# The running sum of the gates: its carried row spread by DMA and added by GpSimd, in place of a last-row product

## The chip, the core and the metric

One Trainium2 chip, one core. The time is the device time of one execution in microseconds (us). The engines are TensorE (PE), VectorE (DVE), ScalarE (ACT), GpSimd (POOL) and SyncE (SP), which issues all DMA transfers here. Each engine works through its own list of instructions in order; they wait for one another by semaphores.

## What is computed

Two layers on x of shape (2, 1024, 256). In each layer the normed x goes through a sequence block and a feed-forward block, and both are added to x. The part that the change touches is in the second layer: 16 heads with 64 slots each, whose gates have a running sum over time.

```python
s = hs @ Ws1.T @ Ws2.T + bs2                   # (T, 16 heads x 64)
s = jnp.clip(s, -CLAMP, CLAMP).reshape(B, T, H, M).transpose(0, 2, 1, 3)
z = jax.lax.cumlogsumexp(s, axis=2)
es = jnp.exp(s)
enz = jnp.exp(-z)                              # = 1 / running sum of es over time
A = jnp.where(mask, jnp.einsum('bhtd,bhjd->bhtj', q, k) * scale, 0.0)
ok = enz * jnp.einsum('bhtj,bhjm->bhtm', A, es)
qv = jax.nn.softmax(ok, axis=-1)
W2 = jnp.where(mask, jnp.einsum('bhtm,bhjm->bhtj', qv * enz, es), 0.0)
o = jnp.einsum('bhtj,bhjd->bhtd', W2, v)
```

The rest of that block is rope on q and k, the norm and gate of o, and the output product. The first layer's feed-forward needs the 102nd largest of 1024 values of each row, which DVE finds by 13 rounds of MAX8 and MATCH_REPLACE. The second layer's feed-forward is two products with a SiLU between them and one product back.

## The kernel before

A prologue of about 190 us does the norms, the first layer's recurrence and the tables of weights. Then 16 tiles of 128 time steps follow (eight for each sequence), each in four steps g = 0 to 3 of four heads (one group). Tile 0 and the last two tiles are written out; tiles 1 to 13 run in a loop on each engine. The order of the work is written out by hand: every engine has a function `step(i, g)` (DVE's at L1253, ScalarE's at L906, TensorE's at L628, GpSimd's at L1464, SyncE's at L459), and each step mixes work of several ages: `now` is group g, `nxt` is the next group (its projections, rope and gates), `prv` and `prv2` the groups one and two back (second product, output). The first layer's feed-forward for tiles i+1 and i+2 (the `l0_` functions) is spread over the same steps: top-k on DVE (L1011, L1014), its products on TensorE at the end of step 1.

The running sum of a group is 128 rows (time) by 256 columns (4 heads x 64). TensorE makes it with two products into bank 3 (L643, L644; the profile shows them at the helper L483): `tri` (a triangle of ones) by `es` sums inside the tile, and `last_row` (a matrix that is zero but for its row 127) by the group's columns of `csum` adds the last row of the tile before to every row. ScalarE copies the result to `csum` (L916, shown at the helper L820, semaphore c_cs), and DVE takes its reciprocal into `enz` (L1302, 1.74 us). `enz` is read by DVE at L1316 (scores times enz) and by GpSimd at L1485 (pr = softmax numerators times enz). At the start of a sequence DVE sets `s_qk` and `csum` to zero (`renew`, semaphore reset_qk).

What stands around these in one step:
- TensorE: L635 transposes q and k into banks 0 and 1, then the two products of the running sum, L652 transposes pr of the group before, L657 transposes es, then the wait for c_qkT (L659) and further on the products of q and k (p_a). In step 0 the feed-forward's down and gate products come between, in step 3 its up products; both need c_qkT's wait to have passed.
- ScalarE: `sg` of this group (L974, which waits for GpSimd's L1492 of the step before), two copies qkT (L913, L914), the copy of the running sum, then pT and esT.
- DVE: the masks L1291 and L1295, the reciprocal L1302, two steps of top-k, rope (L1244, L1245), then the sums and scores L1312 to L1333.
- GpSimd: rope's second half (L1477, L1478) after DVE's rope and p_su, in step 2 the norm of the next tile (L1418 to L1425), pr (L1485), o times sg (L1492) and two small ones (L1497, L1499). In step 1 it first splits xnT into three parts (`l0_parts`).
- SyncE: in step 0 the load of x_in, in step 1 the store of a finished tile, in step 2 the load of xy_in. DVE reads x_in at L990 in step 0.

Of the kernel before, what the change touches and what calls it, by code (L numbers as in the profile page):

```python
# [16 lines left out]
F32 = mybir.dt.float32  # L17
# [3 lines left out]
ALU = mybir.AluOpType  # L21
# [25 lines left out]
LUT_AT = (0, KD * INTER, 2 * KD * INTER)  # L47
LUT_END = LUT_AT[2] + KI * D
ARENA = 12544
MISC = 11  # L50
Y_STEPS = 4
N_SOFT = 4
N_TOP = 2 * ROUNDS
# [17 lines left out]
def reached(eng, sem, tile, per_tile, nth):  # L71

    value = tile * per_tile + nth
    if isinstance(value, int) and value <= 0:
        return
    eng.wait_ge(sem, value)
# [17 lines left out]
def build(nc, a, out):  # L94
    with ExitStack() as ctx:
        def sb(name, shape, dt=F32):
            return ctx.enter_context(nc.sbuf_tensor(name, shape, dt))

        def sem(name):
            return ctx.enter_context(nc.semaphore(name))  # L100
# [18 lines left out]
        b_syn = sb("b_syn", [P, NSYN])  # L119
        rows = sb("rows", [P, 3, D])  # L120
        tri = sb("tri", [P, P])
        last_row = sb("last_row", [P, P])
        ident = sb("ident", [P, P])
        ident_b = sb("ident_b", [P, P], BF16)
        cols = sb("cols", [P, 6, KD])
# [6 lines left out]

        s_qk = sb("s_qk", [P, HEADS * M])
        s_v = sb("s_v", [P, HEADS // 2, DK])
        csum = sb("csum", [P, HEADS * M])


        zbuf = sb("zbuf", [P, 2, NSYN])
# [25 lines left out]
        def cut(words):  # L164
# [58 lines left out]
                 arena[:, 4096:4096 + KI * D // 2].bitcast(BF16)]  # L223
        hot = arena[:, ARENA - KI * D:ARENA].bitcast(BF16).rearrange("p (s n) -> p s n", s=2)
        diag = [x.bitcast(BF16).rearrange("p (k n) -> p k n", k=LUT)
                for x in (s_qk[:, :], s_v[:, :, :].rearrange("p h n -> p (h n)"), csum[:, :])]
        lut = rope_now[:, 0:48].rearrange("p (s k) -> p s k", s=3)
        lut_b = rope_now[:, 48:72].bitcast(BF16).rearrange("p (s k) -> p s k", s=3)
        syn_raw = zbuf[:, :, :].rearrange("p a n -> p (a n)").rearrange("p (k n) -> p k n", k=KD)
        tern_tmp = arena[:, 4096:6144]  # L230

        xy_dram = nc.dram_tensor("xy_scratch", (TILES * P, D), F32, kind="Internal").ap()


# [87 lines left out]
        c_qkT = sem("c_qkT")  # L322
        p_cs = sem("p_cs")
        c_cs = sem("c_cs")
        v_enz = sem("v_enz")
        p_esT = sem("p_esT")
        c_esT = sem("c_esT")
# [51 lines left out]
        def parts(i, g):  # L379


            if not isinstance(i, int):
                return (True,) * 6
            n, end = GROUPS * i + g, GROUPS * TILES
            return 0 <= n < end, n + 1 < end, 0 < n <= end, 1 < n <= end + 1, i + 1 < TILES, i + 2 < TILES
# [3 lines left out]
        def _(sp):  # L389
# [29 lines left out]
            for dst, src in (  # L419
                (b_syn[:], a["b_syn"].to_broadcast([P, NSYN])),  # L420
                (rows[:, 0, :], a["b_out"].to_broadcast([P, D])), (rows[:, 1, :], a["gamma"].to_broadcast([P, D])),
                (rows[:, 2, :], a["beta"].to_broadcast([P, D])), (gnorm[:], a["gnorm"]),
                (tri[:], a["tri"]), (last_row[:], a["last_row"]),
                (rope_tab[:], a["rope"].rearrange("(t p) n -> p t n", p=P)),
                (ws1[:], a["ws1T"].rearrange("(k p) n -> p k n", p=P)),
                (ws2[0:16, :], a["ws2T"]), (ws2[16:17, :], a["bs2"]),
            ):
                sp.dma_start(dst, src).then_inc(ld_misc, 16)
# [29 lines left out]

            def step(i, g):  # L459
                now, nxt, prv, prv2, tile1, tile2 = parts(i, g)  # L460
                if g == 0 and tile2:
                    reached(sp, st_out, i - 1, 16, 0)
                    apart(sp)
                    load_x(i + 2)
                if g == 1 and has_before(i):
                    reached(sp, v_fin, i, 1, 0)
                    sp.dma_start(out[bass.ds((i - 1) * P, P), :], o_fin[:]).then_inc(st_out, 16)
                if g == 2 and tile2:
                    load_xy(i + 2)
# [5 lines left out]
            load_xy(1)  # L475
            tiles(sp, step)
            sp.wait_ge(st_out, 16 * TILES)


        @block.tensor  # L480
        def _(pe):
# [146 lines left out]
            def step(i, g):  # L628
                now, nxt, prv, prv2, tile1, tile2 = parts(i, g)
                n1, p1, p2 = (g + 1) % GROUPS, (g - 1) % GROUPS, (g - 2) % GROUPS  # L630
                if now:

                    unit(pe, g_rope, i, g, 2, 2)
                    for h in range(2 * GH):
                        ins = pe.transpose(bank[:, h // GH, (h % GH) * P:(h % GH + 1) * P], qk[:, h * P:(h + 1) * P], ident[:])  # L635
                    ins.then_inc(p_qkT, 1)

                    unit(pe, c_es, i, g)
                    if g == 0:
                        reached(pe, reset_qk, i, 2, 2)  # L640
                    if g == 2 and tile1:
                        reached(pe, z_v, i + 1, VZ, 1)
                    mm(bank[:, 3, 0:256], tri[:], es[:, g % 2, :], True, False)  # L643
                    mm(bank[:, 3, 0:256], last_row[:], csum[:, g * 256:(g + 1) * 256], False, True).then_inc(p_cs, 1)  # L644
                if prv:

                    unit(pe, v_soft, i, g - 1, N_SOFT, N_SOFT)
# [76 lines left out]
                if now:  # L724

                    unit(pe, v_a, i, g)
                    unit(pe, v_su, i, g - GROUPS)
                    for h in range(GH):
                        s = (GH * g + h) * M
                        mm(bank[:, 4, h * M:(h + 1) * M], am[:, h * P:(h + 1) * P], es[:, g % 2, h * M:(h + 1) * M], True, False)  # L730
                        ins = mm(bank[:, 4, h * M:(h + 1) * M], qkT[:, h * P:(h + 1) * P], s_qk[:, s:s + M], False, True)
                    ins.then_inc(p_ok, 1)

                    unit(pe, c_esT, i, g)
                    unit(pe, v_w2, i, g - 1)
# [82 lines left out]
        def _(act):  # L818
# [87 lines left out]
            def step(i, g):  # L906
                now, nxt, prv, prv2, tile1, tile2 = parts(i, g)
                p1 = (g - 1) % GROUPS
                if now:

                    unit(act, p_qkT, i, g)
                    unit(act, p_ok, i, g - 1)
                    copy(qkT[:, 0:512], bank[:, 0, :]).then_inc(c_qkT, 1)  # L913
                    copy(qkT[:, 512:1024], bank[:, 1, :]).then_inc(c_qkT, 1)  # L914
                    unit(act, p_cs, i, g)
                    copy(csum[:, g * 256:(g + 1) * 256], bank[:, 3, 0:256]).then_inc(c_cs, 1)  # L916
                if prv:
                    unit(act, p_pT, i, g - 1)
                    unit(act, p_o, i, g - 2)
# [63 lines left out]
        def _(dve):  # L983
# [269 lines left out]
            def step(i, g):  # L1253
# [43 lines left out]
                if g == 3 and tile1:  # L1297
                    x_low(i + 1)
                if now:
                    unit(dve, c_cs, i, g)  # L1300
                    unit(dve, v_soft, i, g - 1, N_SOFT, N_SOFT)
                    dve.reciprocal(enz, csum[:, g * 256:(g + 1) * 256]).then_inc(v_enz, 1)  # L1302
                if g >= 0:
                    some(2)
                if nxt:
# [12 lines left out]
                    dve.tensor_reduce(small[:, 0, :], heads(ox, M), AX.X, ALU.min).then_inc(v_soft, 1)  # L1318
                if g == 3 and tile1:
                    reached(dve, p_ok, i, GROUPS, GROUPS)  # L1320
                    reached(dve, c_cs, i, GROUPS, GROUPS)
                    renew(i + 1, [s_qk[:], csum[:]], reset_qk)
                if g == 2 and tile1:
                    l0_norm(i + 1, 1)
                if prv:
# [41 lines left out]
                    l0_norm(i + 1, 3)  # L1367
                if g == -1:
                    dve.wait_ge(t_hot, 3 * LUT)
                    renew(0, [s_qk[:], csum[:]], reset_qk)  # L1370
                some(len(top))

            step(0, -1)
# [4 lines left out]
        def _(pool):  # L1378
# [84 lines left out]

            def step(i, g):  # L1464
                now, nxt, prv, prv2, tile1, tile2 = parts(i, g)
                if g == 3 and tile1:
                    unit(pool, v_rope, i, g, 2, 2)
                    apart(pool)
                    rope_rows(i + 1)
# [97 lines left out]
```

## Time and profile before

| | us |
|---|---|
| median of 3 runs (1621.6 to 1623.01) | 1622.21 |
| the profiled execution | 1622.38 |
| its span, from the first to the last instruction | 1620.3 |
| PE busy | 1508.9 (93%) |
| DVE busy | 1348.9 (83%) |
| ACT busy | 570.2 (35%) |
| POOL busy | 551.7 (34%) |

The busy time of an engine is the sum of its instructions; a wait isn't in it. The page also cuts the span into 40 equal slices. Each digit below is the granted TensorE clock in a slice, in tenths of full speed (9 is 90% or more):

```profile
span 1620.3 us, 28840 instructions
...
PEclk9999799999999999999999999999999999999998
```

The clock is lower in one slice, at 162 to 203 us, where the tiles begin. The tiles of the loop repeat each other to a few hundredths of a microsecond: 88.73 us each, with steps of 24.17, 25.12, 17.04 and 22.40 us (from one L635 to the next). A row of a timeline gives the start and the length of an instruction or of a run of like ones, with the idle time of its engine before it and what ended it.

### The profile page before, as it was taken

The page shows a single profiled execution, that of the slowest core. Times are in us where ns is not written, and L with a number is a line of the kernel's source. Part 1 is how long each engine was busy: PE and PEld are TensorE (multiplying, and loading weights), DVE is VectorE, ACT ScalarE, POOL GpSimd, SP SyncE. Part 2 cuts the span into 40 slices and gives each one's busy share as a digit, 9 for nine tenths or more (in the row PEclk, how much of TensorE's full clock was granted, in tenths as well). Part 3 has the DMA queues.
Part 4 walks back from the last instruction along what each step waited for, and adds up shares of the span by engine and source line. Part 5 has one row for each costly group of instructions (what it writes and reads, how often), then busy time and mean ns, then how long its engine had stood idle before and what let it go on. Part 6 is the DMA issues. An engine that isn't in the chain of part 4 may idle for free.

```text
span 1620.3 us, 28840 instructions
## 1 busy us (share of the span) xinstructions
PE 1508.9 (93%) x9731; PEld 1078.8 (67%) x9756; DVE 1348.9 (83%) x1978; ACT 570.2 (35%) x1852; POOL 551.7 (34%) x622
## 2 busy tenths in 40 slices
PE   3889689999999999999999999999999999999997
PEld 1444357777777767776777767777767767677775
DVE  7889888989797988889897989888897979797553
ACT  2134523333333233333233332333333343323342
POOL 3103434333433243433334332434333343423231
PEclk9999799999999999999999999999999999999998
DMA  8040000000000000000000000000000000000000
GB/s 309 33 159 27 7 1 8 4 8 0 10 0 6 4 3 6 3 6 3 6 0 10 0 10 0 3 6 3 6 3 6 0 10 0 6 1 4 1 4 4
DMA packets 20303, 27.69 MB, mean 17 GB/s; under 512 B 2277, under 2 KB 18329, under 8 KB 19242
## 3 DMA queue, kind: packets, MB, share of 16 engines
q1 hardware_dynamic: 20266, 27.20, 4.9%
q8 instruction: 23, 0.38, 0.1%
q14 instruction: 14, 0.11, 0.0%
HBM read 23.00 MB, written 4.19 MB: 17 GB/s over the span
## 4 chain that ended last, share of the span: by engine, by line
PE 56%; DVE 20%; issue 10%; ACT 7%; POOL 5%; DVEq 1%; DMA 0%; POOLq 0%; ACTq 0%; SPq 0%
PE bank L483 51%; ACT arena L820 3%; DVE arena L1302 3%; DVE zbuf L1011 3%; DVE arena L1245 2%; PE bank L683 2%; DVE top L1014 2%; DVE zbuf L1022 1%; DVE arena L1244 1%; POOL arena L1478 1%; POOL arena L1492 1%; ACT arena L960 1%; PE bank L507 1%; ACT arena L955 1%; DVE w_f L1074 1%
## 5 line engine op out<-in xcount | busy, mean ns | idle before, releaser
L820 ACT ACTIVATE arena<-bank 128x512 f32<-128x512 f32 (+2 forms) x400 | 205.8, 555 | 815.9 <-PE bank L483 524.3
L483 PE MATMUL bank<-arena 128*128 128x128 f32 (+3 forms) x3072 | 385.5, 282 | 12.6 <-DVE s_qk L1312 7.0
L483 PEld LDWEIGHTS bank<-arena 128*128 128x128 f32 (+2 forms) x3072 | 324.7, 181 | 65.8 <-issue 32.1
L483 PE MATMUL bank<-w_f,x_f 128*128 128x512 f16 x1536 | 358.8, 384 | 3.4 <-DVE arena L1279 3.1
L1477 POOL TENSOR_TENSOR arena<-arena 128x512 f32<-128x512 f32 x64 | 81.3, 1270 | 761.4 <-DVE arena L1245 551.5
L1014 DVE MAX8 top<-zbuf 128x8 f32<-128x1024 f32 x208 | 253.9, 1221 | 18.1 <-DVE zbuf L1011 9.7
L483 PEld LDWEIGHTS bank<-w_f,x_f 128*128 128x128 f16 x1536 | 143.5, 99 | 182.4 <-issue 20.6
L1011 DVE MATCH_REPLACE8 zbuf<-top,zbuf 128x1024 f32<-128x1024 f32 x192 | 231.3, 1204 | 0.0
L483 PE MATMUL bank<-wo,arena 128*128 128x256 f32 x512 | 127.9, 393 | 3.7 <-ACT arena L820 0.7
L1302 DVE RECIPROCAL arena<-csum 128x256 f32<-128x256 f32 x64 | 111.3, 1738 | 0.0
L483 PE MATMUL bank<-xT,w_lut 128*128 128x128 f32 (+1 forms) x768 | 99.4, 283 | 12.4 <-ACT arena L820 12.4
L483 PEld LDWEIGHTS bank<-wo,arena 128*128 128x128 f32 x512 | 93.1, 192 | 23.4 <-ACT arena L820 13.1
L483 PEld LDWEIGHTS bank<-xT,w_lut 128*128 128x128 f32 (+1 forms) x768 | 87.5, 183 | 25.0 <-ACT arena L820 16.2
L483 PE MATMUL bank<-s_qk,arena 128*128 128x64 f32 x512 | 99.1, 275 | 0.0
L1492 POOL TENSOR_TENSOR arena<-arena 128x512 f32<-128x512 f32 x64 | 94.2, 1471 | 9.3 <-ACT arena L820 9.3
L955 ACT ACTIVATE arena<-arena,small 128x64 f32<-128x64 f32 x256 | 85.5, 337 | 28.5 <-DVE small L1318 28.4
L1351 DVE TENSOR_TENSOR arena<-arena,small 128x256 f32<-128x256 f32 x64 | 80.1, 1252 | 13.3 <-POOL arena L1485 12.3
L1244 DVE TENSOR_TENSOR arena<-bank,rope_now 128x1024 f32<-128x1024 f32 x64 | 77.4, 1209 | 12.8 <-PE bank L483 10.5
L1478 POOL TENSOR_TENSOR arena<-arena 128x512 f32<-128x512 f32 x64 | 82.2, 1285 | 0.0
L483 PEld LDWEIGHTS bank<-s_qk,arena 128*128 128x128 f32 x512 | 77.9, 192 | 0.0
L1245 DVE TENSOR_TENSOR arena<-bank,rope_now 128x1024 f32<-128x1024 f32 x64 | 77.7, 1214 | 0.0
L960 ACT ACTIVATE arena<-arena 128x128 f32<-128x128 f32 x256 | 75.0, 295 | 0.0
(180 smaller groups left out, 2301.6 us busy)
## 6 DMA issues: line engine op xcount, KB each, us to landing
wo<-in_u SPq DMA_DIRECT2D x4, 512.0 KB, 5.5
x_in<-in_u SPq DMA_DIRECT2D x16, 128.0 KB, 2.0
w_f<-in_wqT SPq DMA_DIRECT2D x2, 1024.0 KB, 6.2
w_f<-in_wvT SPq DMA_DIRECT2D x2, 1024.0 KB, 5.8
xy_scratch<-wo SPq DMA_DIRECT2D x4, 512.0 KB, 10.2
wo<-in_woT SPq DMA_DIRECT2D x1, 2048.0 KB, 9.3
xy_in<-xy_scratch SPq DMA_DIRECT2D x16, 128.0 KB, 2.0
result<-x_in SPq DMA_DIRECT2D x16, 128.0 KB, 1.7
```

The source lines that it names most:

```text
L483: return pe.matmul(o, lhsT, rhs, start=start, stop=stop)
L820: return act.activation(o, i_, ACT.Copy, scale=scale)
L955: act.activation(x, x, ACT.Exp, bias=small[:, 0, h:h + 1], scale=-1.0, accum_out=small[:, 1, h:h + 1]).then_inc(c_soft, 1)
L960: act.activation(am[:, w * P:(w + 1) * P], o_sb[:, w * P:(w + 1) * P], ACT.Square, accum_out=small[:, 4, w:w + 1]).then_inc(c_o, 1)
L1011: dve.match_replace(out=zw, in_to_replace=top8[:, r % 2, :], in_values=src, imm_value=LOW).then_inc(z_top, 1)
L1014: dve.max(out=top8[:, r % 2, :], in_=src).then_inc(z_top, 1)
L1244: tt(t1.rearrange("p (h a m) -> p h a m", a=2, m=64), v, cos, ALU.mult).then_inc(v_rope, 1)
L1245: tt(t2.rearrange("p (h a m) -> p h a m", a=2, m=64), v[:, :, ::-1, :], sin, ALU.mult).then_inc(v_rope, 1)
L1302: dve.reciprocal(enz, csum[:, g * 256:(g + 1) * 256]).then_inc(v_enz, 1)
L1477: tt(half(qk, 0), half(t1, 0), half(t2, 0), ALU.subtract).then_inc(g_rope, 1)
L1478: tt(half(qk, 1), half(t1, 1), half(t2, 1), ALU.add).then_inc(g_rope, 1)
L1492: tt(to, o, sg[:, (g - 1) % 2, :].rearrange("p (q b n) -> p b q n", b=2, q=2), ALU.mult).then_inc(g_osg, 1)
```

## The change

The product with `last_row` is dropped. ScalarE now copies the sum inside the tile straight into `enz`, after waiting for GpSimd's last reading of it (g_pr of the group before). GpSimd adds `carry`, a tensor that holds the last row of the tile before in all 128 partitions. SyncE stores row 127 of the result to a scratch tensor in memory (1 KB, st_row) and, when this has landed, loads it back to all 128 partitions as the group's `carry` for the next tile (ld_carry). DVE waits for st_row instead of c_cs and takes the reciprocal in place. The wait for reset_qk moves from ahead of the running sum to the products that read `s_qk`, and to GpSimd's addition. At the end of each tile DVE waits for the four carry loads before it may zero `carry`.

```diff
@@ sync @@
             def step(i, g):
                 now, nxt, prv, prv2, tile1, tile2 = parts(i, g)
+                if now:
+                    unit(sp, g_cs, i, g)
+                    sp.dma_start(carry_dram[g:g + 1, :], enz[P - 1:P, :]).then_inc(st_row, 16)
+                    unit(sp, st_row, i, g, 16, 16)
+                    sp.dma_start(carry[:, g * 256:(g + 1) * 256], carry_dram[g:g + 1, :].to_broadcast([P, 256])).then_inc(ld_carry[g], 16)
                 if g == 0 and tile2:
@@ tensor @@
                     unit(pe, c_es, i, g)
-                    if g == 0:
-                        reached(pe, reset_qk, i, 2, 2)
                     if g == 2 and tile1:
                         reached(pe, z_v, i + 1, VZ, 1)
-                    mm(bank[:, 3, 0:256], tri[:], es[:, g % 2, :], True, False)
-                    mm(bank[:, 3, 0:256], last_row[:], csum[:, g * 256:(g + 1) * 256], False, True).then_inc(p_cs, 1)
+                    mm(bank[:, 3, 0:256], tri[:], es[:, g % 2, :], True, True).then_inc(p_cs, 1)
...
                     unit(pe, v_su, i, g - GROUPS)
+                    if g == 0:
+                        reached(pe, reset_qk, i, 2, 2)
                     for h in range(GH):
@@ scalar @@
                     unit(act, p_cs, i, g)
-                    copy(csum[:, g * 256:(g + 1) * 256], bank[:, 3, 0:256]).then_inc(c_cs, 1)
+                    unit(act, g_pr, i, g - 1)
+                    copy(enz, bank[:, 3, 0:256]).then_inc(c_cs, 1)
@@ vector @@
                 if now:
-                    unit(dve, c_cs, i, g)
+                    unit(dve, st_row, i, g, 16, 16)
                     unit(dve, v_soft, i, g - 1, N_SOFT, N_SOFT)
-                    dve.reciprocal(enz, csum[:, g * 256:(g + 1) * 256]).then_inc(v_enz, 1)
+                    dve.reciprocal(enz, enz).then_inc(v_enz, 1)
...
-                    reached(dve, c_cs, i, GROUPS, GROUPS)
-                    renew(i + 1, [s_qk[:], csum[:]], reset_qk)
+                    for n in range(GROUPS):
+                        reached(dve, ld_carry[n], i, 16, 16)
+                    renew(i + 1, [s_qk[:], carry[:]], reset_qk)
@@ gpsimd @@
                 now, nxt, prv, prv2, tile1, tile2 = parts(i, g)
+                if now:
+                    unit(pool, c_cs, i, g)
+                    if g == 0:
+                        reached(pool, reset_qk, i, 2, 2)
+                    reached(pool, ld_carry[g], i, 16, 0)
+                    tt(enz, enz, carry[:, g * 256:(g + 1) * 256], ALU.add).then_inc(g_cs, 1)
                 if g == 3 and tile1:
```

The `last_row` constant and its 64 KB load go too (MISC falls from 11 to 10), and `csum` becomes `carry`, of the same size.

## Rows read from the trace of the kernel before

**Rows 1.** The page, part 1: busy time of each engine (share) and instructions.

```profile
PE 1508.9 (93%) x9731; PEld 1078.8 (67%) x9756; DVE 1348.9 (83%) x1978; ACT 570.2 (35%) x1852; POOL 551.7 (34%) x622
```

**Rows 2.** Busy by stretch, tile 9: us, PE, PEld, DVE, ACT, POOL, PEclk, DMA share.

```profile
1040.88:1057.92 17.04, 17.00 (x119) 12.63 (x118) 13.87 (x23) 6.01 (x24) 5.56 (x8) 1.00 0.00 0
...
sum 88.73, PE 86.00 PEld 63.36 DVE 76.75 ACT 31.74 POOL 32.35; mean PE 21.50 PEld 15.84 DVE 19.19 ACT 7.94 POOL 8.09
```

**Rows 3.** Chain that ended last, tile 9, step 2: start us, us, what.

```profile
1045.99 1.74 DVE arena L1302
...
1051.42 1.14 DVE arena L1245
...
1058.57 1.24 POOL arena L1492
```

**Rows 4.** Timeline of TensorE, tile 9: start us, us, instruction [idle before <-releaser].

```profile
1018.75 1.13 PE L483 MATMUL bank<-arena 128*128 128x128 f32 x8 [0.33 <-ACT arena L820]
...
1042.19 0.59 PE L483 MATMUL bank<-csum,last_row 128*128 128x256 f32 x2
...
1042.84 0.38 PE L657 MATMUL bank<-ident,arena 128*128 128x128 f32 x2
1043.10 1.16 PE L483 MATMUL bank<-arena 128*128 128x128 f32 x8
...
1061.60 3.07 PE L483 MATMUL bank<-xT,w_lut 128*128 128x128 f32 x24 [0.81 <-ACT arena L820]
```

**Rows 5.** Timeline of ScalarE, tile 9: copies of qkT and of the running sum.

```profile
993.90 0.40 ACT L820 ACTIVATE csum<-bank 128x256 f32<-128x256 f32 x1
...
1018.49 0.41 ACT L820 ACTIVATE csum<-bank 128x256 f32<-128x256 f32 x1
...
1041.96 1.09 ACT L820 ACTIVATE arena<-bank 128x512 f32<-128x512 f32 x2 [5.31 <-PE bank L635]
1042.93 0.39 ACT L820 ACTIVATE csum<-bank 128x256 f32<-128x256 f32 x1
...
1061.43 0.40 ACT L820 ACTIVATE csum<-bank 128x256 f32<-128x256 f32 x1
```

**Rows 6.** Timeline of DVE, tile 9: L990 and the reciprocals of steps 1 and 3.

```profile
1002.72 0.40 DVE L990 TENSOR_SCALAR xn<-x_in,mean,rstd 128x256 f32<-128x256 f32 x1
...
1022.87 1.74 DVE L1302 RECIPROCAL arena<-csum 128x256 f32<-128x256 f32 x1
...
1068.67 1.74 DVE L1302 RECIPROCAL arena<-csum 128x256 f32<-128x256 f32 x1
```

**Rows 7.** Timeline of GpSimd, tile 9.

```profile
1018.57 1.17 POOL L1398 TENSOR_TENSOR xnT<-xnT,x_part 128x256 f32<-128x256 f32 x1 [0.18 <-POOL x_part L1396]
...
1052.71 1.27 POOL L1477 TENSOR_TENSOR arena<-arena 128x512 f32<-128x512 f32 x1 [9.26 <-PE bank L483]
...
1057.15 0.73 POOL L1425 TENSOR_TENSOR x<-norm,xy_in 128x256 f32 x1 [0.38 <-POOL norm L1420]
...
1062.06 0.73 POOL L1404 TENSOR_TENSOR xn_b<-xn,rows 128x256 f32<-128x256 f32 x1
```

**Rows 8.** Timeline of SyncE's queue, tile 9: the load of xy_in.

```profile
1057.90 0.33 SPq L416 DMA_DIRECT2D xy_in<-xy_scratch  x1
```

**Rows 9.** The page, parts 3 and 6: queue totals; issues, KB, us to landing.

```profile
q1 hardware_dynamic: 20266, 27.20, 4.9%
...
x_in<-in_u SPq DMA_DIRECT2D x16, 128.0 KB, 2.0
```

**Rows 10.** View of the output tensor: time from issue to landing.

```profile
DMA to landing us min/median/max: 1.7/1.7/2.3
```

**Rows 11.** Timeline of DVE, tile 14, step 2: the first rope product.

```profile
1492.45 1.23 DVE L1244 TENSOR_TENSOR arena<-bank,rope_now 128x1024 f32<-128x1024 f32 x1 [2.27 <-PE bank L483]
```

**Rows 12.** Timeline of TensorE, tile 0: the first running sum.

```profile
195.16 1.19 PE L483 MATMUL bank<-arena,tri 128*128 128x256 f32 x2 [2.07 <-DVE csum L1225]
```

**Rows 13.** Busy by stretch, tile 0, columns as in rows 2.

```profile
206.00:208.00 2.00, 2.00 (x8) 0.78 (x7) 2.00 (x2) 0.00 (x0) 0.00 (x0) 0.76 0.00 0
```

More of the change, by code:

```diff
@@ L49 @@
 ARENA = 12544
-MISC = 11
+MISC = 10
 Y_STEPS = 4
@@ L121, in build @@
         tri = sb("tri", [P, P])
-        last_row = sb("last_row", [P, P])
         ident = sb("ident", [P, P])
@@ L134, in build @@
         s_v = sb("s_v", [P, HEADS // 2, DK])
-        csum = sb("csum", [P, HEADS * M])
+        carry = sb("carry", [P, HEADS * M])
         zbuf = sb("zbuf", [P, 2, NSYN])
@@ L225, in build @@
         diag = [x.bitcast(BF16).rearrange("p (k n) -> p k n", k=LUT)
-                for x in (s_qk[:, :], s_v[:, :, :].rearrange("p h n -> p (h n)"), csum[:, :])]
+                for x in (s_qk[:, :], s_v[:, :, :].rearrange("p h n -> p (h n)"), carry[:, :])]
         lut = rope_now[:, 0:48].rearrange("p (s k) -> p s k", s=3)
@@ L230, in build @@
         tern_tmp = arena[:, 4096:6144]
+        carry_dram = nc.dram_tensor("carry_scratch", (GROUPS, GH * M), F32, kind="Internal").ap()
         xy_dram = nc.dram_tensor("xy_scratch", (TILES * P, D), F32, kind="Internal").ap()
@@ L324, in build @@
         c_cs = sem("c_cs")
+        g_cs = sem("g_cs")
+        st_row = sem("st_row")
+        ld_carry = [sem(f"ld_carry{n}") for n in range(GROUPS)]
         v_enz = sem("v_enz")
@@ L422, in _ @@
                 (rows[:, 2, :], a["beta"].to_broadcast([P, D])), (gnorm[:], a["gnorm"]),
-                (tri[:], a["tri"]), (last_row[:], a["last_row"]),
+                (tri[:], a["tri"]),
                 (rope_tab[:], a["rope"].rearrange("(t p) n -> p t n", p=P)),
@@ L477, in _ @@
             sp.wait_ge(st_out, 16 * TILES)
+            for g in range(GROUPS):
+                sp.wait_ge(ld_carry[g], 16 * TILES)
         @block.tensor
@@ L1369, in step @@
                     dve.wait_ge(t_hot, 3 * LUT)
-                    renew(0, [s_qk[:], csum[:]], reset_qk)
+                    renew(0, [s_qk[:], carry[:]], reset_qk)
                 some(len(top))
@@ L1527 @@
     tri = _np.triu(_np.ones((P, P), _np.float32))
-    last = _np.zeros((P, P), _np.float32)
-    last[P - 1] = 1.0
     arrays = {
@@ L1533 @@
         "tri": tri,
-        "last_row": last,
         "rope": _np.concatenate([_np.cos(ang), _np.sin(ang)], axis=1).astype(_np.float32),
```

## The prediction, made before the changed kernel was built or run

> **What bounds the kernel now.** I read the page first, then the busy time of each engine in the four steps of one tile of the loop (tile 9), then the chain of work that ended last in that tile, and then the timeline of each engine around the instructions that the change touches. The reader is to see four things.
>
> First, TensorE is busy for 93% of the span [rows 1], and in the loop for 86.00 of a tile's 88.73 us [rows 2]. Taken alone this says that every product removed shortens the kernel. It doesn't, because busy time says nothing of which wait ends last at one place.
>
> Second, the chain of one tile changes hands. In step g=2 (1040.88 to 1057.92, the shortest) it runs through DVE's reciprocal of the running sum at 1045.99, DVE's rope products that end at 1052.56, GpSimd's serial work up to 1059.81, and only then, over ScalarE's copies of qkT, reaches TensorE at 1061.60, which had stood idle for them (0.81 us) [rows 3, 4].
>
> Third, the last-row product is followed by pr and es transposes, and then by the products of q and k, which wait for c_qkT, ScalarE's two copies out of banks 0 and 1. Those copies don't depend on the running sum. In step 2 they end at 1041.96 + 1.09 = 1043.05 and the q-k products start at 1043.10 [rows 4, 5]. In step 1 they start after 0.33 us of idle time, in step 3 after 0.81, both released by ScalarE [rows 4]. Step 0 shows the same pattern, as do all sixteen tiles.
>
> Fourth, the copy of the running sum (c_cs) ends some time before DVE's reciprocal of it starts, as DVE has other things to do first. That spare time is what the change spends: in step 1 from 1018.49 + 0.41 = 1018.90 to 1022.87, 3.97 us; in step 2 from 1042.93 + 0.39 = 1043.32 to 1045.99, 2.67 us; in step 3 from 1061.43 + 0.40 = 1061.83 to 1068.67, 6.84 us [rows 3, 5, 6]. In step 0 the copy ends at 994.30, and DVE is at L990 only at 1002.72, ahead of the reciprocal: over 8 us [rows 5, 6].
>
> **The removed product.** It starts at 1042.19 and the L652 and L657 transposes (0.22 us each, start to start) follow it, the second at 1042.84: so the product takes 1042.84 - 0.22 - 1042.19 = 0.43 us of TensorE [rows 4]. 64 of them are 27.5 us of busy time. Of this I count nothing as gained. In steps 0, 1 and 3 TensorE already waits for ScalarE behind it, so 0.43 us of work becomes 0.43 us more of idle time. In step 2 the q-k products start 0.05 us after the end of the copies, which is as soon as a copy can release them. What hides the whole gain is c_qkT; were that cover gone in step 2 alone, 16 x 0.43 = 6.9 us would come back. The load of the 64 KB constant lies far ahead of its use: nothing.
>
> **The new path from the sum to the reciprocal.** Now ScalarE copies into enz, GpSimd adds carry (L1485's shape), SyncE stores row 127 to memory, and DVE must wait until that store has landed (st_row), as its reciprocal overwrites enz in place. From the end of ScalarE's copy:
> - ScalarE has one wait more (g_pr of the step before). In step 2 that product was finished in step 1, long ago, so it passes: between 0 and 0.1 us, I take 0.05.
> - GpSimd wakes on c_cs and passes a second wait. The nearest row is its rope subtraction, which starts at 1052.71 after DVE's end at 1052.56: 0.15 us [rows 3, 7].
> - The addition, 128x256 f32: 0.73 us, as L1425 [rows 7]. When DVE holds two operands in SBUF, the like operation L1398 took 1.17 us [rows 7]; that is the upper bound. In step 2 DVE reads PSUM at this time, so 0.73.
> - GpSimd to SyncE's issue: L1425 ends at 1057.15 + 0.73 = 1057.88 and the load behind it is issued at 1057.90: 0.02 us [rows 7, 8].
> - The store itself, 1 KB from one partition. No such transfer is in the trace. The stores of 128 KB land after 1.7 us, at most 2.3; the loads after 2.0 [rows 9, 10]. From below: the queue's 20266 packets took 4.9% of 16 engines' span, 0.049 x 16 x 1620.3 / 20266 = 0.063 us each, and a 128-row store has eight on each engine, so one row saves at most 7 x 0.063 = 0.4 us: 1.3. Range 1.3 to 2.3, and I take 1.7, since it is a store and nearest to that row.
> - DVE wakes and passes one more wait: 0.15, as GpSimd above.
>
> The sum is 0.05 + 0.15 + 0.73 + 0.02 + 1.7 + 0.15 = 2.80 us; with the ends of the store 2.4 to 3.4. Against the spare times: steps 0, 1 and 3 (over 8, 3.97, 6.84) cover it, with GpSimd's slower addition too (3.24 in step 1). In step 3 GpSimd is first busy with L1404 until 1062.79, 0.96 us past the copy [rows 7]; that is covered too. Step 2 has 2.67, and is 0.13 us late.
>
> The Trainium skill, DMA: Bandwidth & Descriptors, section "Anatomy of one DMA", says that a transfer has a fixed cost of about 2.0 us, mostly the receipt of the write, whatever its size, and heaviest towards HBM. By that figure, an estimate, the path would be 3.1 us. The trace's 1.7 us for a 128 KB store is below it.
>
> **What the lateness costs.** DVE's reciprocal in step 2 heads the chain [rows 3]: behind it on DVE are a MAX8, a MATCH_REPLACE, and the two rope products, and GpSimd waits for them. GpSimd's work is serial up to L1492, and ScalarE and TensorE wait for that [rows 3, 4]. TensorE can't make up for it, as it is idle at the end of the chain. So the 0.13 us is paid in full in tiles 0 to 13: 14 x 0.13 = 1.8 us. In tile 14, without top-k of a later tile, DVE waits 2.27 us for TensorE ahead of rope and hides it [rows 11]; tile 15 likewise.
>
> **What moves.** GpSimd's wait for c_cs stands ahead of its whole step: l0_parts in step 1, l0_norm in step 2, rope_rows in step 3. Each shifts by under 2 us, and they are read 5 us or more later (l0_parts by l0_z behind the top-k, rope_rows by DVE's next rope): nothing. On SyncE two transfers and a wait on st_row come ahead of each step's loads. The load of x_in was issued right after that of xy_in at 1057.90; now it waits for step 0's store, which lands about 2.7 us after 994.30 + 88.73 = 1083.03. It is issued near 1086.1 and lands near 1088.1 (2.0 [rows 9]), and L990 reads it at 1002.72 + 88.73 = 1091.45: 3 us spare, and past that each us of delay costs one per tile. The carry loads (about 2 us) have a whole tile; DVE's four waits for them at the tile's end follow 6 us after the last store. Nothing. TensorE's wait for reset_qk moves behind its first products: at the start it waited 2.07 us for it [rows 12], during a stretch that DVE's top-k fills anyway. What may change there is the clock: the granted clock between 206 and 208 us was 0.76, i.e. in part at the lower of the two levels (1.2 GHz, not 2.4) [rows 13]. A different pattern of idle time before it could give or cost some 2 us once; I take 0.
>
> **Sum.** 0 (product) + 1.8 (step 2) + 0 = 1.8 us. The profiled execution took 1622.38 us (span 1620.3), the runs' median is 1622.21, 0.17 less. So 1624.2 against the former and 1624.0 against the median. A measurement of this kernel can tell about 0.2% (3.2 us) from no change, so this counts as no change.
>
> **Rivals.**
> - Slower: the store lands like the loads, 2.0 us or more, or a wake-up is dearer. With 2.0 the path is 3.10, step 2 is 0.43 late and 14 x 0.43 = 6.0 us: 1628.2. With 2.3: 0.73 x 14 = 10.2, 1632.4. It decides above 0.2% from 0.23 us of lateness in step 2, a path of 2.90. For it: 1.7 is a median of a store in a quiet queue, and the change adds a transfer behind each. Against it: the payload is 128 times smaller. The page's fixed cost of 2.0 is the same case. Chance 0.33.
> - Faster: the removed product is on TensorE's path. In step 2 alone 6.9 us less: 1615.3; in all steps 27.5 less: 1594.7. For it: 93% busy, and no idle time shown in step 2 at that place. Against: the copies end 0.05 us before. With a lucky clock at the start, chance 0.10.
> - The addition or the store is quicker than I take, so that the path is under 2.67: no cost at all, 1622.2. This lies within the forecast's no change.
>
> **How the numbers follow.** No change, with 0 to 0.23 us of lateness in step 2: 0.57. Slower 0.33, faster 0.10. The range from 1620.0 (no lateness, 2 us back at the start) to 1632.0 (store of 2.3 us) leaves out the product's gain and the worst store.
>
> **What would show it.** TensorE's busy time falls by some 27 us and the idle time ahead of the q-k products (released by ScalarE's copies) grows by about 0.43 us in each step, while the steps 0, 1 and 3 keep their lengths to 0.1 us. In step 2 DVE's reciprocal starts 2.7 to 2.9 us after ScalarE's copy, with idle time released by the store. The store's landing time settles the rest. I am wrong if steps 0, 1 or 3 change in length, if the q-k products start earlier after the L635 transposes, or if step 2's lateness shows up in the step behind it by more or less than its own size.

## The result, and the profile after

The changed kernel takes 1625.4 us, the kernel before 1621.64 us (medians of 20 runs each). The ratio is 1.0022, with a 95% interval from 1.0016 to 1.0029: slower by 3.6 us (the medians differ by 3.8), a little more than the 0.2% up to which the prediction called it no change; the interval reaches below 0.2% too.

The page of the changed kernel, part 1 (busy time of each engine):

```profile
PE 1482.6 (91%) x9628; PEld 1053.5 (65%) x9628; DVE 1354.6 (83%) x1978; ACT 568.7 (35%) x1852; POOL 592.2 (36%) x686
```

TensorE's busy time fell by 1508.9 - 1482.6 = 26.3 us, as the product is gone [rows 1], and yet the span grew from 1620.3 to 1622.8 us. GpSimd has 40 us more: its 64 additions take 54.7 us, and instructions that now stand behind an addition take 14 us less than before, above all the subtractions of `l0_parts` (L1398 before) and the copy of the rope rows, as will be seen. Of DVE, whose instructions are the same in number, the page shows 5.7 us more (1354.6). That is the first sign: no DVE instruction was added, so some of them take longer (L1060, 15 times by 0.41 us, is 6.2 us more; the rest nets out at 0.5 less).

The tiles tell more than the span, since the prologue differs from one execution to the next (1.6 us less in this one than in the kernel before's). From the first L635 transpose to the last one (L645 in the changed kernel) the kernel before takes 1388.41 us and the changed one 1392.02: 3.6 us, as much as the ratio. Behind the last transposes the changed execution takes 0.5 us more. By step, tile 9 of the changed kernel (stretch, us, busy time of PE, PEld, DVE, ACT, POOL, clock, DMA):

```profile
992.38:1016.56 24.18, 23.05 (x156) 17.21 (x155) 22.72 (x34) 7.69 (x29) 6.13 (x8) 1.00 0.05 11
1016.56:1041.69 25.13, 23.98 (x154) 17.14 (x153) 19.87 (x27) 9.98 (x31) 12.26 (x15) 1.00 0.03 10
1041.69:1058.73 17.04, 16.70 (x117) 12.26 (x116) 13.87 (x23) 5.90 (x24) 6.23 (x9) 1.00 0.03 8
1058.73:1081.37 22.64, 20.78 (x147) 15.28 (x146) 20.71 (x32) 8.09 (x29) 10.19 (x13) 1.00 0.06 12
sum 88.99, PE 84.50 PEld 61.89 DVE 77.18 ACT 31.66 POOL 34.80; mean PE 21.13 PEld 15.47 DVE 19.29 ACT 7.91 POOL 8.70
```

Steps 0, 1 and 2 have their old lengths (24.17, 25.12, 17.04). Step 3 has 22.64 instead of 22.40. In the loop's other tiles it is the same to 0.02 us (tile 8 has 0.34 us more in step 1 than its neighbours, in both kernels). So the loss is 0.24 us in 13 tiles, 0.46 in tile 0, 0 in tiles 14 and 15: 3.6 us.

### The profile page after: what moved, and what is told of

Same layout as the page of the kernel before. It is cut to its first block, busy times and chain, and to the rows that moved or that the text cites. A ratio compares the mean times of both kernels' runs of the same rounds, so it can differ in the third digit from the quotient of the medians.

```text
span 1622.8 us, 29162 instructions
## 1 busy us (share of the span) xinstructions
PE 1482.6 (91%) x9628; PEld 1053.5 (65%) x9628; DVE 1354.6 (83%) x1978; ACT 568.7 (35%) x1852; POOL 592.2 (36%) x686
## 4 chain that ended last, share of the span: by engine, by line
PE 59%; DVE 20%; issue 12%; ACT 6%; POOL 2%; DVEq 1%; DMA 0%; ACTq 0%; POOLq 0%; SPq 0%
PE bank L493 55%; DVE zbuf L1021 3%; ACT arena L829 3%; DVE zbuf L1032 1%; PE bank L690 1%; DVE top L1024 1%; DVE arena L1362 1%; PE bank L517 1%; DVE arena L1312 1%; DVE arena L1120 1%; DVE w_f L1084 1%; DVE arena L1296 1%; PE bank L645 1%; DVE arena L1255 1%; DVE arena L1301 1%
## 5 line engine op out<-in xcount | busy, mean ns | idle before, releaser
L829 ACT ACTIVATE arena<-bank 128x512 f32<-128x512 f32 (+2 forms) x464 | 215.0, 535 | 817.6 <-PE bank L493 524.3
L1312 DVE RECIPROCAL arena<-arena 128x256 f32<-128x256 f32 x64 | 111.3, 1739 | 0.0
L1482 POOL TENSOR_TENSOR arena<-arena,carry 128x256 f32<-128x256 f32 x64 | 54.7, 854 | 142.8 <-ACT arena L829 139.6
L1362 DVE TENSOR_TENSOR arena<-arena,small 128x256 f32<-128x256 f32 x64 | 79.8, 1247 | 13.3 <-POOL arena L1502 12.4
```

Of the source, the lines that this page charges most:

```text
L829: return act.activation(o, i_, ACT.Copy, scale=scale)
L1312: dve.reciprocal(enz, enz).then_inc(v_enz, 1)
L1362: tt(heads(pr, M), heads(pr, M), over(small[:, 2, :], M), ALU.mult).then_inc(v_soft, 1)
```

## Where the two traces differ

TensorE around the removed product, tile 9:

```profile
994.95 3.05 PE L493 MATMUL bank<-w_lut,arena 128*128 128x256 f32 x12 [0.66 <-ACT arena L829]
...
1018.59 0.41 PE L659 MATMUL bank<-ident,arena 128*128 128x128 f32 x2 [0.56 <-ACT xnT L829]
...
1043.90 1.16 PE L493 MATMUL bank<-arena 128*128 128x128 f32 x8 [0.30 <-ACT arena L829]
...
1060.94 0.44 PE L659 MATMUL bank<-ident,arena 128*128 128x128 f32 x2 [0.74 <-DVE arena L1362]
...
1062.41 3.06 PE L493 MATMUL bank<-xT,w_lut 128*128 128x128 f32 x24 [0.81 <-ACT arena L829]
...
1070.12 0.60 PE L493 MATMUL bank<-xT,ws 128*16 128x128 f32 x4 [0.19 <-DVE x_f L1189]
```

The same places of step 3 in the kernel before:

```profile
1060.13 0.44 PE L652 MATMUL bank<-ident,arena 128*128 128x128 f32 x2 [0.31 <-DVE arena L1351]
...
1069.05 0.61 PE L483 MATMUL bank<-xT,ws 128*16 128x128 f32 x4
```

The reader is to see that nothing starts earlier, and what hides the product in each step. In step 0 the down products wait 0.66 us for ScalarE's copies of qkT (c_qkT) instead of 0.23. In step 2 the q-k products now wait 0.30 us for them and start 1043.90 - 1041.69 = 2.21 us after the transposes (before: 1043.10 - 1040.88 = 2.22, [rows 2, 4]). In steps 1 and 3 another wait comes first, ahead of the transposes of pr right behind the product (L659, before L652): in step 1 for ScalarE's copy of xnT (0.56 us), in step 3 for DVE's L1362 (L1351 before), 0.74 us instead of 0.31. The wait for c_qkT behind it keeps its 0.81 us in step 3 [rows 4]. The last row of the changed kernel shows a new wait: for DVE's x_low (L1189, before L1179).

SyncE's queue, the store and the carry load of steps 2 and 3:

```profile
1044.96 0.24 SPq L466 DMA_DIRECT2D carry_scratch<-arena  x1
1046.06 0.33 SPq L468 DMA_DIRECT2D carry<-carry_scratch  x1
...
1064.77 0.23 SPq L466 DMA_DIRECT2D carry_scratch<-arena  x1
1065.88 0.32 SPq L468 DMA_DIRECT2D carry<-carry_scratch  x1
```

GpSimd, the additions of steps 2 and 3:

```profile
1044.21 0.72 POOL L1482 TENSOR_TENSOR arena<-arena,carry 128x256 f32<-128x256 f32 x1 [6.97 <-ACT arena L829]
...
1063.56 1.18 POOL L1482 TENSOR_TENSOR arena<-arena,carry 128x256 f32<-128x256 f32 x1
1064.69 0.35 POOL L1459 COPY rope_now<-rope_tab 128x128 f32 x1
```

The load is issued when the store has landed, 1.10 us after the store's issue (1.10 to 1.15 in all 64). I had taken 1.7, and 1.3 as the lower bound.

DVE, the reciprocal of step 2, and then the stretch of step 3 from L1373 to x_low:

```profile
1046.80 1.74 DVE L1312 RECIPROCAL arena<-arena 128x256 f32<-128x256 f32 x1
...
1063.32 0.83 DVE L1373 TENSOR_TENSOR arena<-arena,small 128x512 f32<-128x512 f32 x1
1064.08 0.81 DVE L1060 TENSOR_SCALAR norm<-x,mv,rs 128x256 f32 x1
...
1069.56 0.41 DVE L1189 SCALAR_TENSOR_TENSOR x_f<-bank,x_f 128x256 f16<-128x256 f32 x1
```

In step 2 the reciprocal starts 1046.80 - 1041.69 = 5.11 us after the transposes, exactly as before (1045.99 - 1040.88), 0.74 us after the store had landed. It isn't late. In step 3 the instruction that grew is L1060, which norms a row for the next tile: 0.81 us. The same stretch of the kernel before, where it is L1050, with L1362 ahead of it and x_low (L1179) behind:

```profile
1062.51 0.83 DVE L1362 TENSOR_TENSOR arena<-arena,small 128x512 f32<-128x512 f32 x1
1063.26 0.40 DVE L1050 TENSOR_SCALAR norm<-x,mv,rs 128x256 f32 x1
...
1068.34 0.41 DVE L1179 SCALAR_TENSOR_TENSOR x_f<-bank,x_f 128x256 f16<-128x256 f32 x1
```

It took 0.40 us. What stands beside it now is GpSimd's new addition, which runs from 1063.56 to 1064.74 and needs 1.18 us itself instead of 0.72. I read this so: the two engines delay each other, DVE's L1373 the addition at first, and then the addition L1060. Between there and x_low DVE has no idle time that could take it up (only 0.15 us ahead of a MAX8, for its own MATCH_REPLACE, in both kernels), so x_low ends 0.41 us later, counted from the transposes: 1069.97 - 1058.73 = 11.24 instead of 1068.75 - 1057.92 = 10.83. TensorE starts the next product 0.15 us after x_low's end (1070.12); before, it started 0.30 us after it (1069.05) and didn't wait. 0.15 us of spare time and 0.41 us of delay leave 0.26, and the step grew by 0.24. In tile 14 L1060 takes 0.81 us as well, but x_low of that tile has time to spare, and step 3 keeps its 22.01 us.

## The experiments

Theory A is that GpSimd's addition in step 3 and DVE's L1060 hold each other up where they reach SBUF, and TensorE waits for x_low. (The runs test who holds up whom; that SBUF is the place, none of them shows.) Theory B, from my prediction, is that the path over the store makes the reciprocal late. Runs e1, e2 and e4 tell them apart, e3 and e5 test two terms of my sum, e6 to e9 what covers the product. Each ratio is to the kernel before on the same chip, with its 95% interval.

**e1: the changed kernel, rope rows first.**

```diff
+                if g == 3 and tile1:
+                    unit(pool, v_rope, i, g, 2, 2)
+                    apart(pool)
+                    rope_rows(i + 1)
                 if now:
                     unit(pool, c_cs, i, g)
...
                     tt(enz, enz, carry[:, g * 256:(g + 1) * 256], ALU.add).then_inc(g_cs, 1)
-                if g == 3 and tile1:
-                    unit(pool, v_rope, i, g, 2, 2)
-                    apart(pool)
-                    rope_rows(i + 1)
```

> The changed kernel with one order turned round on GpSimd: in step 3 the copy of the rope rows goes ahead of the addition. Theory A (the two engines' access to SBUF): the change costs its 0.24 us per tile because GpSimd's addition in step 3 runs from 1063.56 to 1064.74 and holds up DVE's L1060 (0.81 us instead of 0.40), and TensorE waits for the x_low behind it. With the copy first, L1060 gets in ahead of the addition and takes 0.40 again, step 3 is back at 22.40 us (22.63 in the changed kernel) and the time is that of the kernel before: ratio 0.999 to 1.001. Theory B (the store's path to the reciprocal is late): the addition and the store are later still, step 3 stays at 22.6 or more, ratio 1.002 or more.

Measured: 1622.71 us, ratio 1.0002 (0.9993 to 1.0011). DVE in step 3 of tile 9:

```profile
1062.84 0.40 DVE L1060 TENSOR_SCALAR norm<-x,mv,rs 128x256 f32 x1
```

GpSimd in the same stretch:

```profile
1062.31 0.76 POOL L1459 COPY rope_now<-rope_tab 128x128 f32 x1
1063.03 0.80 POOL L1486 TENSOR_TENSOR arena<-arena,carry 128x256 f32<-128x256 f32 x1
```

L1060 is back at 0.40 us. The addition begins 0.21 us before L1060 ends, takes 0.80 us and ends beside a MATCH_REPLACE. By stretch, step 3 and the sum of the tile:

```profile
1057.49:1079.88 22.39, 20.72 (x147) 15.26 (x146) 20.31 (x32) 8.09 (x29) 10.22 (x13) 1.00 0.04 12
sum 88.74, PE 84.38 PEld 61.85 DVE 76.79 ACT 31.64 POOL 34.90; mean PE 21.10 PEld 15.46 DVE 19.20 ACT 7.91 POOL 8.72
```

One swap on GpSimd takes the whole loss away, though the addition and the store behind it come later than in the changed kernel. Theory B can't explain that.

**e2: the kernel before, with one addition more.**

```diff
+                if g == 3 and tile2:
+                    unit(pool, c_cs, i, g)
+                    reached(pool, z_xnb, i + 2, 1, 1)
+                    tt(xn_b[:], xn[:], rows[:, 0, :], ALU.add)
                 if g == 3 and tile1:
```

> The kernel before, unchanged but for one GpSimd addition of the same shape in step 3 (xn_b computed a second time, with the same values), behind a wait for c_cs, where the changed kernel has its addition. No DMA, no carry, the product stays. Theory A: this alone makes the loss. DVE's L1050 goes from 0.40 to about 0.8 us, step 3 from 22.40 to about 22.63, ratio 1.002. Theory B: no store, no lateness: step 3 stays at 22.40, ratio 1.000.

Measured: 1626.06 us, ratio 1.0020 (1.0011 to 1.0029). DVE's L1050 in step 3 of tile 9:

```profile
1064.63 0.81 DVE L1050 TENSOR_SCALAR norm<-x,mv,rs 128x256 f32 x1
```

GpSimd, with the added instruction (L1469):

```profile
1064.31 0.99 POOL L1469 TENSOR_TENSOR xn_b<-xn,rows 128x256 f32<-128x256 f32 x1
```

And step 3 and the sum of that tile:

```profile
1059.28:1081.92 22.64, 21.21 (x149) 15.63 (x148) 20.72 (x32) 8.09 (x29) 10.03 (x13) 1.00 0.04 12
sum 88.99, PE 86.04 PEld 63.37 DVE 77.17 ACT 31.75 POOL 32.95; mean PE 21.51 PEld 15.84 DVE 19.29 ACT 7.94 POOL 8.24
```

With the product still there, and no carry, no store and no wait on a store, one GpSimd instruction in this place makes the loss. It accounts for the changed kernel's to 0.02 us per tile.

**e3: the kernel before, without the product.**

```diff
-                    mm(bank[:, 3, 0:256], tri[:], es[:, g % 2, :], True, False)
-                    mm(bank[:, 3, 0:256], last_row[:], csum[:, g * 256:(g + 1) * 256], False, True).then_inc(p_cs, 1)
+                    mm(bank[:, 3, 0:256], tri[:], es[:, g % 2, :], True, True).then_inc(p_cs, 1)
```

> The kernel before without the last-row product, and nothing in its place (the running sum leaves out what earlier tiles carried). It measures what the product is worth. My prediction's step: nothing, since c_qkT ends the wait behind it in every step: steps stay at 24.17, 25.13, 17.04, 22.40 to 0.05 us, TensorE's busy time falls by about 26 us, ratio 0.998 to 1.001. Rival: the product is on TensorE's path, in step 2 alone (16 x 0.43 = 6.9 us, ratio 0.996) or in all steps (27.5 us, ratio 0.983).

Measured: 1623.14 us, ratio 0.9998 (0.9989 to 1.0007). Its page, part 1:

```profile
PE 1483.5 (91%) x9603; PEld 1054.2 (65%) x9628; DVE 1350.0 (83%) x1978; ACT 568.8 (35%) x1852; POOL 551.6 (34%) x622
```

And step 2 and the sum of tile 9:

```profile
1042.17:1059.21 17.04, 16.70 (x117) 12.26 (x116) 13.87 (x23) 5.90 (x24) 5.56 (x8) 1.00 0.00 0
...
sum 88.75, PE 84.40 PEld 61.85 DVE 76.78 ACT 31.64 POOL 32.37; mean PE 21.10 PEld 15.46 DVE 19.19 ACT 7.91 POOL 8.09
```

25.4 us of TensorE's busy time are gone, and the tile is what it was (88.73). The product was worth nothing, in any step. (In tile 0 this execution took 1.9 us more in step 0, 28.24 us: an execution's start varies by that much.)

**e4: the changed kernel, with the sum in ox.**

```diff
-                    copy(enz, bank[:, 3, 0:256]).then_inc(c_cs, 1)
+                    copy(ox, bank[:, 3, 0:256]).then_inc(c_cs, 1)
...
-                    unit(dve, st_row, i, g, 16, 16)
+                    unit(dve, g_cs, i, g)
                     unit(dve, v_soft, i, g - 1, N_SOFT, N_SOFT)
-                    dve.reciprocal(enz, enz).then_inc(v_enz, 1)
+                    dve.reciprocal(enz, ox).then_inc(v_enz, 1)
...
                     unit(dve, v_enz, i, g)
+                    unit(dve, st_row, i, g, 16, 16)
```

> The changed kernel with the sum kept in ox (free at that time) instead of enz: DVE's reciprocal reads it and writes enz, so that it waits for the addition alone, and the wait for the store moves to L1326, six us later. GpSimd's addition keeps its place. Theory A: no difference from the changed kernel, step 3 at 22.63, ratio 1.002. Theory B (the reciprocal waits for the store too long): the lateness goes, step 3 at 22.40, ratio 1.000.

Measured: 1626.76 us, ratio 1.0023 (1.0014 to 1.0032), and DVE's L1060 in tile 9 as in the changed kernel:

```profile
1064.30 0.81 DVE L1060 TENSOR_SCALAR norm<-x,mv,rs 128x256 f32 x1
```

Taking the store off the path to the reciprocal changes nothing: theory B falls for the kernel as it is.

**e5: the changed kernel with two stores.** It asks what the path costs once it is late.

```diff
-                    unit(sp, st_row, i, g, 16, 16)
+                    unit(sp, st_row, i, g, 16, 32)
+                    sp.dma_start(carry_dram[g:g + 1, :], enz[P - 1:P, :]).then_inc(st_row, 16)
+                    unit(sp, st_row, i, g, 32, 32)
...
-                    unit(dve, st_row, i, g, 16, 16)
+                    unit(dve, st_row, i, g, 32, 32)
```

> The changed kernel with row 127 stored twice, one after the other, and DVE's reciprocal waiting for the second: the path from the sum to the reciprocal grows by one store, 1.10 us by the distance between SyncE's two issues in the changed kernel. It tests the step of my prediction that prices a lateness. In the changed kernel's step 2 the store has landed by 1046.06 and the reciprocal starts at 1046.80, so there are 0.6 us to spare (steps 1 and 3 have 1.9 and more). 1.10 less 0.6 leaves DVE 0.5 us late in step 2, and if a lateness there is paid in full, it shows 0.5 us later at the end of the chain: step 2 stays at 17.04, step 3 goes from 22.63 to about 23.1, the tile from 88.97 to about 89.5, ratio to the kernel before 1.006 to 1.007. Rival: DVE makes up for it ahead of rope, as in tile 14, and the ratio stays at 1.002.

Measured: 1635.37 us, ratio 1.0090 (1.0075 to 1.0105), more than either expected. SyncE's queue in step 2 of tile 9, both stores and the load:

```profile
1052.17 0.24 SPq L466 DMA_DIRECT2D carry_scratch<-arena  x1
1053.28 0.24 SPq L468 DMA_DIRECT2D carry_scratch<-arena  x1
1054.39 0.34 SPq L470 DMA_DIRECT2D carry<-carry_scratch  x1
```

DVE's reciprocal of that step, released by the second store:

```profile
1054.40 1.75 DVE L1314 RECIPROCAL arena<-arena 128x256 f32<-128x256 f32 x1 [0.31 <-DMA carry_scratch<-arena]
```

DVE's L1364 (L1362 in the changed kernel) at the start of step 3, and TensorE's wait for x_low later in it:

```profile
1066.91 1.47 DVE L1364 TENSOR_TENSOR arena<-arena,small 128x256 f32<-128x256 f32 x1
...
1077.60 0.60 PE L495 MATMUL bank<-xT,ws 128*16 128x128 f32 x4 [0.18 <-DVE x_f L1191]
```

By stretch: steps 2 and 3 of tile 9, and then two stretches of tile 3:

```profile
1048.90:1065.94 17.04, 16.69 (x118) 12.26 (x116) 13.94 (x23) 5.90 (x24) 5.94 (x8) 1.00 0.03 8
1065.94:1088.86 22.92, 20.78 (x148) 15.28 (x147) 21.00 (x32) 8.09 (x29) 10.47 (x14) 1.00 0.04 12
531.00:533.00 2.00, 1.78 (x11) 1.79 (x12) 2.00 (x4) 0.99 (x4) 1.92 (x4) 0.71 0.00 0
533.00:535.00 2.00, 2.00 (x11) 2.00 (x10) 1.89 (x3) 0.00 (x0) 0.84 (x2) 0.50 0.00 1
```

Each store takes 1.11 us here, and DVE starts 0.01 us after the load's issue, so 1.1 us is the time from issue to DVE's start as well. The reciprocal starts 1054.40 - 1048.90 = 5.50 us after the transposes, 0.39 late. Step 2 keeps 17.04, and step 3 has 22.92, 0.28 more than the changed kernel. So of 0.39 us late, 0.28 arrive and 0.11 are made up. At GpSimd's rope, which waits for both DVE and TensorE's p_su (the row in [rows 7] names TensorE), there was a little to spare that I had put at zero: the rope now starts 0.30 us later, released by DVE. From there the chain of [rows 3] is 0.28 us late to its end, TensorE's products behind ScalarE's copies. But that is not what ends step 3 in this kernel, where TensorE waits for x_low at the end, by 0.18 us (0.19 in the changed kernel); the chain alone could have cost only the 0.09 us by which it passes that wait. DVE is 0.28 us late too, from L1364 on, which took 1.47 us instead of 1.23: it runs beside GpSimd's L1511, and that is 0.28 us later. So by the rows the lateness reaches x_low through the same kind of collision; this was not tested by itself. From the first to the last transposes this execution takes 9.8 us more than the changed kernel's (1401.85 against 1392.02). Of these, 4 us are this lateness over 14 tiles. Another 4 us come from tiles 3, 7 and 10, whose step 3 took 24.3 us instead of 22.9: in tile 3 the granted clock was 0.71 of full speed (both levels mixed) and then 0.50 (the lower of the two) from 531 to 535 us, after TensorE had stood idle for 1.03 and 0.81 us at the start of that step. In tiles 7 and 10 it fell at the same place of the step. The loop's other tiles have the same idle times (1.02 and 0.81 us in tile 9), and there the clock stayed at 1.00. The last 1.7 us are in steps 0 and 1 of tile 0. That the idle time brought the lower clock was not tested, and why three tiles in fourteen were struck stays open.

**e6: the kernel before, with ScalarE's Tanh behind the copies in steps 0 and 3.** In step 0 the first wait behind the product is for ScalarE's two copies, in step 3 it is the second; the copies stand behind the Tanh of the gates. Here and in e7 the Tanh is moved behind them.

```diff
                     copy(qkT[:, 512:1024], bank[:, 1, :]).then_inc(c_qkT, 1)
+                    if g in (0, 3) and not (g == 0 and isinstance(i, int) and i == 0):
+                        tanh_g(i, g - 1)
...
-                if nxt:
-                    unit(act, p_g, i, g + 1)
-                    unit(act, g_osg, i, g - 1)
-                    act.activation(sg[:, (g + 1) % 2, :], bank[:, 4, :], ACT.Tanh, scale=half_unscale).then_inc(c_th, 1)
+                if nxt and g not in (2, 3):
+                    tanh_g(i, g)
```

> The kernel before, with ScalarE's Tanh of the gates (L974) moved behind the two copies of qkT in steps 0 and 3: the cover over the product (c_qkT) ends some 0.7 us earlier there. What is late next is DVE: it has 0.15 us of idle time at L1279 in step 0 and x_low leaves TensorE 0.2 us in step 3. So 0.35 us per tile at most: tile 88.4 to 88.6, ratio 0.997 to 0.999. Rival: TensorE is free at last and gains its idle time of both steps (0.23 + 0.81), ratio 0.989.

Measured: 1629.13 us, ratio 1.0051 (1.0037 to 1.0065): a miss. Step 3 did fall, from 22.40 to 22.21 us, but step 0 rose from 24.17 to 24.97. DVE in step 0 of tile 9:

```profile
999.12 0.69 DVE L1363 SCALAR_TENSOR_TENSOR arena<-arena,bank 128x512 f32<-128x512 f32 x1 [0.94 <-ACT arena L909]
```

DVE has no time to give in this step, and now it stands for 0.94 us waiting for the Tanh. I had looked at who waits for the copies and not at who waits for what I moved behind them.

**e7: the kernel of e1 with the same move.**

> The kernel of run e1 (changed kernel, rope rows first) with the same move of the Tanh as in run e6. Against e6 it differs by the change itself, without its collision: if the product counts once its cover is thinner, this one is faster than e6 by up to 0.43 us in steps 0 and 3 (28 x 0.43 = 12 us, 0.7%). If DVE is late next in both steps, as I expect, both have the same tile to 0.1 us, ratio 0.997 to 0.999. It is also the candidate for a version that beats both kernels.

Measured: 1635.13 us, ratio 1.0087 (1.0073 to 1.0100), a miss too. Step 0 has 25.44 us, 0.47 more than in e6. DVE in step 0 of tile 9:

```profile
1002.46 1.16 DVE L1378 TENSOR_TENSOR arena<-arena,small 128x512 f32<-128x512 f32 x1
```

L1378 (the changed kernel's L1373) reads two operands in SBUF. In the kernel before it took 0.68 us in step 0; here GpSimd's addition runs from 1002.35 to 1003.08 beside it, and it takes 1.16, 0.48 more. This is the step's further loss, and a second case of theory A, in another step and with another instruction. Of the product's absence nothing is to be seen in this run's time: in step 0 it became 0.38 us more of waiting for ScalarE.

**e8 and e9: the Tanh moved in step 3 alone**, in the kernel before (e8) and in that of e1 (e9).

```diff
-                    if g in (0, 3) and not (g == 0 and isinstance(i, int) and i == 0):
+                    if g == 3:
                         tanh_g(i, g - 1)
...
-                if nxt and g not in (2, 3):
+                if nxt and g != 2:
                     tanh_g(i, g)
```

> The kernel before, with the Tanh of the gates moved behind the qkT copies in step 3 alone. In run e6 step 3 fell from 22.40 to 22.22 and step 0 rose from 24.17 to 24.97, as DVE's L1363 waited for the Tanh. Without the move in step 0, 0.18 us per tile should be left as a gain, and 1.1 us in tile 14's step 3: 13 x 0.18 + 1.1 + 0.1 = 3.5 us, ratio 0.997 to 0.999. If the moved Tanh had served something else in step 0, the gain fails.

> The kernel of run e1 with the same move in step 3 alone. In run e7 step 0 rose by 0.48 us more than in e6, as GpSimd's addition, later there because of the moved Tanh, held up DVE's L1378 (1.16 us instead of 0.68). With step 0 left alone both go: the same tile as e8, about 88.56, ratio 0.997 to 0.999, a version faster than both kernels by a little. If the product's absence counted, it would be faster than e8.

Measured: e8 1618.14 us, ratio 0.9976 (0.9967 to 0.9984); e9 1617.68 us, ratio 0.9974 (0.9965 to 0.9984). By stretch, step 3 and the sum of tile 9 of e9:

```profile
1057.80:1080.03 22.23, 20.51 (x148) 15.24 (x147) 20.31 (x32) 8.18 (x29) 10.22 (x13) 1.00 0.04 12
sum 88.59, PE 84.24 PEld 61.82 DVE 76.78 ACT 31.75 POOL 34.88; mean PE 21.06 PEld 15.45 DVE 19.19 ACT 7.94 POOL 8.72
```

TensorE in step 3 of the same tile:

```profile
1060.01 0.44 PE L659 MATMUL bank<-ident,arena 128*128 128x128 f32 x2 [0.74 <-DVE arena L1367]
...
1068.77 0.60 PE L493 MATMUL bank<-xT,ws 128*16 128x128 f32 x4 [0.86 <-DVE x_f L1194]
```

Both are faster than the kernel before, by some 4 us, and so than the changed kernel, and they are equal: with the product (e8, 88.57 us in tile 9) or without it (e9, 88.59). So the change, freed of its collision, is neutral here too. The product was not uncovered, though: the wait for c_qkT is gone in step 3, but the one for DVE ahead of it is there still (0.31 us with the product, 0.74 without), and further on TensorE waits 0.86 us for x_low in both.

## Why the prediction was right or wrong

- **The removed product is worth nothing: right, and shown.** e3 takes it out alone (0.9998), e8 and e9 compare with and without. But c_qkT is what TensorE waits for behind it in steps 0 and 2 alone, where the idle time grew by 0.43 and 0.30 us. In steps 1 and 3 it is ScalarE's copy of xnT and DVE's L1351. I had read the idle time that ends with ScalarE's copies and not the one ahead of the transposes of pr (0.31 us in step 3, for DVE). So my sign that the wait for c_qkT grows by 0.43 us in each step fails in these two, and the worth of zero holds there for another reason than mine.
- **The path over the store: wrong in size, and so in its result.** I took 1.7 us for the store and put its lower end at 1.3; it is 1.1 to the wait's end. The wake-ups were too dear as well: from ScalarE's copy to the addition 0.08 us instead of 0.20, and from the store's landing to DVE 0.01 in e5 instead of 0.15. The path measures 1.9 us, not 2.80. (Off the path, the carry loads took 2.9 us where I had said about 2, and the loads of x_in 2.5 instead of 2.0; both had the time.) I had worked out the lower end from the packets of a 128 KB store, as if that store's fixed part were all that remained, and it wasn't low enough. With 1.1 alone the path isn't late in step 2, and the 1.8 us that I forecast are not there (e4, and the unchanged 5.11 us). The Trainium skill's fixed cost of about 2.0 us (DMA: Bandwidth & Descriptors, "Anatomy of one DMA"), which I had weighed and not used, is further off. That section describes transfers that GpSimd issues, and SyncE issues this one. The measured 1.10 us decides.
- **The price of a lateness in step 2: nearly right in size, not in its route.** Of 0.39 us late, 0.28 arrive (e5). "Paid in full" was too much by what TensorE's p_su still hides. The chain of [rows 3] is late by as much at its end, but what ends the step in e5 is x_low, late through DVE's L1364.
- **"GpSimd is busy until 1062.79 in step 3; that is covered too": the step that failed.** I asked there whether the addition comes in time for the reciprocal, and it does, with 4 us to spare. I didn't ask what it does to DVE. I had the row that warned of it, L1398 taking 1.17 us instead of its usual time [rows 7], and used it as a price for GpSimd alone. The other direction wasn't priced: 13 x 0.24 us in the loop and 0.30 us in tile 0's step 3, 3.4 us. With 0.16 us for steps 0 and 1 of tile 0 it is the whole 3.6.
- **The clock at the start.** Steps 0 and 1 of tile 0 took 25.09 + 25.37 instead of 26.38 + 23.92: 0.16 us more together. I had left 2 us either way and taken 0. One execution against one tells little here: e3's took 1.9 us more than the kernel before's in these steps, e5's 1.8.
- **The time and its sign.** 1625.4 lies in the range, 1.4 us from the forecast, but by the wrong mechanism: 3.6 us of a cause that I hadn't priced, in place of 1.8 us of one that isn't there. I gave no change 0.57 and slower 0.33. The measured 0.22% is on the slower side of that line, and the rival that I had put there (a late store) isn't what made it slower.

## What to carry to other kernels

An instruction added on an idle engine has two prices: when its result is ready, and whom it holds up while it runs. For GpSimd beside a full DVE, lay it over DVE's timeline first; an instruction that takes longer there than its like elsewhere in the same trace (0.83 beside 0.68, 1.17 beside 0.67) marks such a place. A product removed from TensorE is worth nothing where TensorE's next wait is for something that the product doesn't feed. Look for that wait at the first instruction behind the product, not at the first large one.

## What the runs showed of the hardware

- GpSimd and DVE hold each other up: DVE's TENSOR_SCALAR on 128x256 f32 took 0.81 us beside a GpSimd addition and 0.40 without (e1, e2); DVE's TENSOR_TENSOR of two SBUF operands, 128x512, took 1.16 instead of 0.68 (e7); GpSimd's additions took 1.18 (changed kernel), 0.99 (e2) or 0.80 (e1) instead of 0.73. The Trainium skill, GPSIMD Engine Reference, "Key points", says that GpSimd shares its SBUF interfaces with VectorE, with contention against DVE instructions with two SBUF inputs or in a two-port mode. By that rule the trace agrees for L1378. The norm instruction reads one tensor and two columns of scalars from SBUF; which of the two conditions it meets no run here shows, but it was held up in every tile of the loop.
- A MATCH_REPLACE on 128x1024 f32 beside the end of the same addition took 1.20 us, as everywhere (e1).
- A store of one 1 KB row from SBUF to memory released the waiting SyncE 1.10 to 1.15 us after its issue (64 in the changed kernel), and DVE as soon (e5); 128 rows took 1.7 [rows 10].
